# Low halves kept inside the words of the weights, chunk pairs split in one VectorE instruction, masked part moved to VectorE, and TensorE given filler matmuls in a six-layer fp32-accurate attention kernel

## The chip, the cores and the metric

One core of one Trainium2 chip runs the whole program. The metric is the device time of one execution in microseconds; the median of three runs is what stands for a kernel. Engines are named as in the profile: PE is TensorE (PEld its weight loads), DVE is VectorE, ACT is ScalarE, POOL is GpSimd, SP is SyncE, which issues the DMAs.

## The reference

The input is x, 2 x 1024 x 128 in fp32. Half a feed-forward block (an int4-rounded 128 x 128 weight plus a low-rank term) is added before and after a six-layer transformer. What takes the time is the transformer:

```python
smask[i, j] = (i & j) == 0                       # Sierpinski mask, 1024 x 1024
for each of 6 layers:                            # 16 heads of 8 columns
    q, k, v = h @ wq + bq, h @ wk + bk, h @ wv + bv
    scores = (q @ k.T) * scale * smask           # masked scores are 0, not -inf
    a = softmax(scores)                          # so masked keys still have weight exp(0 - max)
    h = ln(h + (a @ v) @ wo + bo)
    h = ln(h + gelu(h @ w1 + b1) @ w2 + b2)      # 128 -> 512 -> 128
```

Only pairs with i & j == 0 need a score. For all masked keys together one weight per query is enough (`em`, the exponential of minus the maximum): it multiplies a sum of values (`csum`) into the numerator and a count (`nm`) into the denominator.

## The kernel before, in words

**Phases.** The program is a chain of phases, one for each layer and batch element (12 with attention). A phase works on three things at once, software-pipelined: the attention of the current element (`cur`), the tail of the other element (`tb`: output projection, norms, MLP), and its next projections (`nxt`). A loop of five passes, two phases each, holds ten such full phases; the boundary at 437 us is one where a new pass begins, that at 566 us one within a pass.

**The order.** It is written out by hand. `FLOW` is a list of 78 positions: 4 sets of heads x 16 chunks, with 8 positions `("f1", i)` for the first MLP matmul put in at `AT_MLP`, and 6 `("end", i)`. Every engine walks the same list and, at each position, issues what the tables of places say (`AT_COMPACT`, `AT_OUTPUT`, ...). Every engine executes its own list strictly in order.

**Attention by chunks.** A chunk is up to 512 score columns of one set of heads, gathered from key groups that the mask leaves. Chunks 0 to 14 have 512 columns, chunk 15 has 96. For each chunk n, PE computes scores into `s2` (L741), ACT writes `probs = exp(...)` in fp32 (L1015), DVE writes `plo`, a bf16 array, as probs minus its high bf16 half (L1502, `split_weights`), and `LAG` = 4 positions later (`products()`) PE multiplies both halves with the values (`weigh`, L752 and L758), into the PSUM tile `sums`: 32 rows for the high values, 32 for the low ones and 32 for the denominator, hence values of 96 columns. `probs` and `plo` have `BUFS` = 9 buffers.

**Maxima.** The exact row maximum of each query is computed first, in two halves of 23 chunks each: PE (L722) into `s1`, DVE reduces (L1480, L1483, `reduce_max`). `START_1, STEPS_1` and `START_0, STEPS_0` spread them evenly. When the last of half 0 is reduced, `negate_max` (DVE L1491), `turn_max` (PE L787), `turned_max` (ACT L1031) and `row_maxima` (PE L796, ACT L1040) turn it into rows, and SP copies them by DMA into `qs` (L568). The first scores of the next phase (`second_pass(0, 0)`) wait for that DMA. A phase boundary is this chain.

**Masked part.** PE sums the values (L809), ACT takes the total and writes `csum` = total - sum (`masked_sums`, L1080 and L1082), ACT writes `em` (L1074). POOL clears em[:, 0], multiplies `csum` by `em` (L1239, `weigh_c`) and `em` by `nm` (L1244, `count_masked`), and near the end adds them to 96 rows of `den` (L1249, `add_den`) and `num` (L1254, `add_num`). DVE adds the last 32 rows (L1510, L1516, `take_sums`).

**Tail.** After the attention of a phase, in the next one: `compact_sums` (PE L823), `invert` and `ratio` (DVE), `output` (PE L837, L847), `add_product` with statistics (DVE L1547, L1347, L1350), the square root on POOL (L1184, L1185), `norm` (DVE L1556 for the first four tiles, ACT L1058 for the others), `turn` (PE L638), `turned` (ACT L1047), `mlp_1` (PE L865, fp32), gelu (ACT L1068), `mlp_2` (PE L875), and once more statistics, norm and turn.

## Time and profile before

| | |
|---|---|
| median of 3 runs | 1664.81 us (1662.22 to 1668.24) |
| profiled execution, its own time | 1663.48 us |
| span of the profile | 1661.7 us |
| PE, PEld busy | 78%, 60% |
| DVE busy | 77% |
| ACT, POOL busy | 58%, 26% |
| mean granted TensorE clock | 0.861 |

The span is the time from the first to the last instruction. Busy shares are averages over stages with different limits, so they don't say what bounds the kernel; the stretches do. The granted clock is 1.0 (2.4 GHz) or 0.5 (1.2 GHz) at any moment.

### The profile page before, as it was taken

How to read it: one execution, taken by the hardware profiler on the slowest of the kernel's cores; microseconds unless marked ns; L12 is line 12 of the kernel's file. 1: busy time of each engine (PE TensorE's matmuls, PEld its weight loads, DVE VectorE, ACT ScalarE, POOL GpSimd, SP SyncE). 2: the span in 40 equal slices, each digit the busy share in tenths (PEclk: the TensorE clock that was granted, in tenths of full speed). 3: DMA queues.
4: the chain of work that ended last, by engine and by line, in shares of the span. 5: the costliest groups of instructions: out<-in, count | busy, mean ns of one | idle time of the engine just before them, and what ended most of it. 6: DMA issues, size and time to landing. Idle time of an engine off the chain costs nothing.

```text
span 1661.7 us, 30716 instructions
## 1 busy us (share of the span) xinstructions
PE 1300.3 (78%) x10890; PEld 990.8 (60%) x10890; DVE 1276.7 (77%) x2498; ACT 962.0 (58%) x1739; POOL 437.6 (26%) x638
## 2 busy tenths in 40 slices
PE   3588788788788788788788777878868878888774
PEld 2256566666666666656656656656656666666554
DVE  6689769769769858768868957967976976976775
ACT  5366466556547557556655746655646655655641
POOL 7301421321322312302402312222132132131424
PEclk8679789789789789889979969979979978978886
DMA  3333303304303203212121230330330330320000
GB/s 80 81 66 89 66 1 68 66 1 89 68 1 67 56 12 71 50 36 51 26 59 25 65 67 5 65 66 1 88 67 1 68 66 1 88 62 1 2 29 26
DMA packets 62339, 78.93 MB, mean 47 GB/s; under 512 B 10248, under 2 KB 49176, under 8 KB 57308
## 3 DMA queue, kind: packets, MB, share of 16 engines
q1 hardware_dynamic: 62176, 76.79, 20.8%
q8 instruction: 98, 1.61, 0.4%
q14 instruction: 65, 0.53, 0.1%
HBM read 11.36 MB, written 2.10 MB: 8 GB/s over the span
## 4 chain that ended last, share of the span: by engine, by line
PE 48%; DVE 31%; issue 9%; ACT 7%; DMA 4%; SPq 1%; POOL 0%; DVEq 0%; ACTq 0%; POOLq 0%
DVE plo L1502 10%; PE sums L758 9%; PE s L865 6%; DVE mx L1483 6%; PE s L722 5%; PE s L741 5%; PE work L875 5%; DMA km<-xn 3%; PE sums L752 2%; ACT probs L1015 2%; DVE stats L1347 2%; PE work L823 2%; PE work L638 2%; PE work L809 2%; PE work L837 2%
## 5 line engine op out<-in xcount | busy, mean ns | idle before, releaser
L1015 ACT ACTIVATE probs<-s 128x512 f32<-128x512 f32 (+1 forms) x768 | 437.0, 575 | 379.7 <-PE s L741 368.4
L1502 DVE TENSOR_TENSOR plo<-probs 128x512 bf16<-128x512 f32 (+1 forms) x768 | 546.1, 727 | 113.5 <-ACT probs L1015 86.8
L1483 DVE TENSOR_REDUCE mx<-s 128x1 f32<-128x512 f32 (+3 forms) x600 | 346.4, 592 | 158.2 <-PE s L722 152.8
L741 PE MATMUL s<-qs,ks 128*128 128x128 f16 (+4 forms) x1584 | 314.4, 287 | 56.7 <-ACT probs L1015 36.0
L722 PE MATMUL s<-km,xq 68*128 68x128 f16 (+5 forms) x1584 | 233.3, 255 | 91.2 <-DVE mx L1483 69.4
L758 PE MATMUL sums<-probs,vbh 128*96 128x128 bf16 (+4 forms) x2208 | 290.8, 249 | 3.4 <-DVE plo L1502 2.7
L758 PE MATMUL sums<-plo,vbh 128*96 128x128 bf16 (+4 forms) x2208 | 284.2, 247 | 0.0
L722 PEld LDWEIGHTS s<-km,xq 68*128 68x128 f16 x1584 | 125.4, 119 | 200.3 <-DVE mx L1483 113.0
L758 PEld LDWEIGHTS sums<-probs,vbh 128*96 128x96 bf16 x2208 | 208.2, 137 | 45.9 <-issue 24.1
L758 PEld LDWEIGHTS sums<-plo,vbh 128*96 128x96 bf16 x2208 | 200.9, 137 | 2.3
L741 PEld LDWEIGHTS s<-qs,ks 128*128 128x128 f16 x1584 | 136.6, 106 | 102.6 <-ACT probs L1015 58.9
L1184 POOL TENSOR_SCALAR rstd<-mv 128x4 f32<-128x4 f32 (+1 forms) x58 | 15.6, 269 | 602.1 <-DVE mv L1350 601.8
L1295 POOL COPY vbh<-v_hl 32x128 bf16<-32x128 bf16 x192 | 92.2, 480 | 218.4 <-issue 180.9
L865 PE MATMUL s<-ht,w_sb 128*128 128x512 f32 x192 | 120.5, 717 | 11.8 <-ACT ht L1047 11.4
L875 PE MATMUL work<-w_sb,hid 128*128 128x128 f32 x768 | 101.4, 275 | 0.0
L638 PE MATMUL work<-ident_sb,xn 128*128 128x128 f32 x176 | 40.4, 372 | 69.8 <-DVE xn L1556 68.5
L1236 POOL MEMSET em<- 128x1 f32 x12 | 1.2, 98 | 354.0 <-ACT em L1074 354.0
L1047 ACT ACTIVATE ht<-work,tcols_sb 128x512 f32<-128x512 f32 x44 | 34.2, 777 | 103.0 <-PE work L638 103.0
L875 PEld LDWEIGHTS work<-w_sb,hid 128*128 128x128 f32 x768 | 93.5, 192 | 0.0
L1068 ACT ACTIVATE hid<-s,tcols_sb 128x512 f32<-128x512 f32 x96 | 65.8, 687 | 39.4 <-PE s L865 38.9
L1185 POOL TENSOR_TENSOR rstd<-rstd,mhalf 128x4 f32<-128x4 f32 (+1 forms) x58 | 83.5, 1440 | 4.8
L1286 POOL COPY vbh<-v_hl 32x128 bf16<-32x128 bf16 x192 | 74.7, 389 | 13.0 <-POOL vbh L1286 2.0
(144 smaller groups left out, 1871.1 us busy)
## 6 DMA issues: line engine op xcount, KB each, us to landing
ks<-hid SPq DMA_DIRECT2D x96, 256.0 KB, 4.2
xq<-hid SPq DMA_DIRECT2D x48, 256.0 KB, 4.1
ks<-k4lo SPq DMA_DIRECT2D x48, 256.0 KB, 3.7
qs<-q_hl SPq DMA_DIRECT2D x144, 64.0 KB, 2.9
km<-xn SPq DMA_DIRECT2D x24, 128.0 KB, 4.9
w_sb<-in_w SPq DMA_DIRECT2D x12, 256.0 KB, 3.5
rows_sb<-in_rows SPq DMA_DIRECT2D x6, 256.0 KB, 3.9
h<-in_x SPq DMA_DIRECT2D x2, 512.0 KB, 4.5
```

The costliest lines, as they stand in the source:

```text
L638: last = pe.transpose(dst[:, i * P:(i + 1) * P], xn[:, 4 * g + i, :], ident_sb[:])
L722: mm = pe.matmul(o, xq[0:MROWS, f // GB, f % GB:8 * QM * GB:GB], rhs, start=True, stop=True)
L741: mm = pe.matmul(dst if f == 0 else packed(dst, f, 5), ks[:, u, f, :, :].rearrange("p i j -> p (i j)"), rhs, start=True, stop=True)
L758: mm = pe.matmul(queries(dst[:, g * BANK:(g + 1) * BANK], f & 15, 4), lhs, packed(part, f & 15, 4), start=False, stop=True, skip_group_che ...
L865: pe.matmul(s2[:, i % 2, :], w1_sb[:, c * P:(c + 1) * P], ht[:, tb * T + g * BANK:][:, 0:BANK], start=True, stop=True).then_inc(S.f1_ready, 1)
L875: mm = pe.matmul(W.bank(("f2", g))[:, i * P:(i + 1) * P], hid[:, c, t * P:(t + 1) * P], w2_sb[:, c, :], start=False, stop=(c == HC - 1), s ...
L1015: act.activation(probs[:, ph.buffer(n), 0:used], s2[:, c % 2, 0:used], ACT.Exp, scale=SCALE).then_inc(S.p_ready, 1)
L1185: ins = pool.tensor_tensor(rstd[:, b, t], rstd[:, b, t], mhalf[:, t], ALU.pow)
L1286: pool.tensor_copy(dst, src).then_inc(S.vb3, 1)
L1295: pool.tensor_copy(dst, src).then_inc(S.vb01_lo, 1)
L1483: ins = dve.tensor_reduce(mx[:, s, g:g + k], s1[:, c % 2, at:at + k * n].rearrange("p (k n) -> p k n", n=n), AX_X, ALU.max)
L1502: dve.tensor_tensor(plo[:, ph.buffer(n), 0:used], w, high, ALU.subtract).then_inc(S.lo_ready, 1)
```

## The change

- `split_weights` runs at odd chunks only and covers two neighbouring buffers in one instruction (1,024 columns, or 608 with chunk 15). The low halves are written as bf16 into the low 16 bits of the same fp32 words, so `plo` goes away. `weigh` reads high and low as columns two elements apart. `BUFS` goes from 9 to 8.
- The values have 128 columns (32 zero ones) instead of 96, and `sums` is written in full.
- The masked part: ACT only takes the total (`masked_total`); DVE makes (sum - total) * em from PSUM in one instruction for each half (`weigh_masked`), em * nm (`count_masked`), the addition to 96 rows of `den`, and one subtraction of csum over all 128 rows of `num`. POOL only clears em[:, 0].
- `keep_busy(n)` issues n matmuls of 512 columns with a constant, 32-column stationary operand into rows 96 to 127 of `sums`, which nobody reads; `FILL` has 20 of them in a full phase.
- All places move: the maxima follow two written-out lists, `EVAC` is 3, `weigh` waits for its pair, the tail starts its output one position earlier.

```diff
-BUFS = 9
+BUFS = 8
-EVAC = 4
+EVAC = 3
-AT_MLP = (0, 11)
+AT_MLP = (0, 10)
-AT_COMPACT, AT_EXPAND, AT_OUTPUT = (0, 0), (0, 3), (0, 6)
-AT_MLP_2 = (0, 11)
-AT_PROJECT, AT_QUERIES, AT_KEYS = (1, 5), (1, 6), (1, 8)
-AT_MASKED, AT_EM, AT_WEIGH_C = (2, 5), (2, 8), (2, 11)
-AT_VALUES, AT_PLACE_0, AT_PLACE_1, AT_PLACE_2 = (3, 5), (3, 7), (0, 5), (1, 4)
-AT_ADD_DEN, AT_ADD_NUM = (3, 14), (3, 14)
-START_1, STEPS_1 = (0, 6), 23
-START_0, STEPS_0 = (2, 2), 28
+AT_COMPACT, AT_EXPAND, AT_OUTPUT = (0, 1), (0, 3), (0, 5)
+AT_MLP_2 = (0, 10)
+AT_PROJECT, AT_QUERIES, AT_KEYS = (1, 3), (1, 4), (1, 7)
+AT_MASKED, AT_EM, AT_WEIGH_C, AT_COUNT = (2, 10), (2, 6), (2, 10), (2, 15)
+AT_VALUES, AT_PLACE_0, AT_PLACE_1, AT_PLACE_2 = (3, 4), (3, 7), (0, 2), (1, 0)
+FIRST_1 = (8, 9, 10, 10, 11, 12, 13, 16, 17, 17, 18, 19, 19, 20, 20, 23, 24, 25, 25, 25, 25, 26, 29)
+FIRST_0 = (42, 43, 44, 45, 46, 47, 49, 50, 52, 53, 55, 57, 57, 59, 59, 60, 62, 63, 65, 67, 67, 70, 71)
+FILL = (...)   # 3 at position 2, 2 at 10, 2 at 39, 4 at 45, 3 at 53, 2 at 62, 2 at 71, 2 at 73
...
-            last = places[s, c] = max(at((s, c)) + LAG, end + EVAC + c // 2, last)
+            last = places[s, c] = max(at((s, c)) + LAG, at((s, c | 1)) + 1, end + EVAC + c // 2, last)
...
-        vbh = sb("vbh", [P, SETS, G, 96], BF16)
+        vbh = sb("vbh", [P, SETS, G, P], BF16)
-        plo = sb("plo", [P, BUFS, BANK], BF16)
...
+                def keep_busy(n):
+                    for _ in range(n):
+                        pe.matmul(sums[96:P, 0:BANK], mask7[:, 0:32], mask7[:].unsqueeze(1).to_broadcast([P, 4, P]),
+                                  start=False, stop=True, skip_group_check=True)
...
-                    pe.wait_ge(S.lo_ready, n + 1)
-                    high = w.bitcast(BF16).rearrange("p (n two) -> p n two", two=2)[:, :, 1]
-                    mm = weigh_with(vbh[:, u, :, :], (high, plo[:, ph.buffer(n), :]), sums[0:96, :], c)
+                    pe.wait_ge(S.lo_ready, n // 2 + 1)
+                    low, high = (w.bitcast(BF16).rearrange("p (n two) -> p n two", two=2)[:, :, i] for i in range(2))
+                    mm = weigh_with(vbh[:, u, :, :], (high, low), sums[:], c)
...
-                    used = sum(x[-1] for x in in_chunk(c))
-                    w = probs[:, ph.buffer(n), 0:used]
-                    high = w.bitcast(BF16).rearrange("p (n two) -> p n two", two=2)[:, :, 1]
-                    dve.tensor_tensor(plo[:, ph.buffer(n), 0:used], w, high, ALU.subtract).then_inc(S.lo_ready, 1)
+                    used = BANK + sum(x[-1] for x in in_chunk(c))
+                    k = ph.buffer(n - 1)
+                    w = probs[:, k:k + 2, :].rearrange("p b n -> p (b n)")[:, 0:used]
+                    halves = w.bitcast(BF16).rearrange("p (n two) -> p n two", two=2)
+                    dve.tensor_tensor(halves[:, :, 0], w, halves[:, :, 1], ALU.subtract).then_inc(S.lo_ready, 1)
...
                     if u == SETS - 1:
+                        dve.wait_ge(S.den_evac, SETS - 1)
+                        dve.tensor_tensor(den[0:96, :], den[0:96, :], em[0:96, :], ALU.add).then_inc(S.den_last, 1)
...
-                        dve.tensor_tensor(num[r, cur, :], num[r, cur, :], csum[r, :], ALU.add).then_inc(S.num_last, 1)
+                        dve.tensor_tensor(num[:, cur, :], num[:, cur, :], csum[:], ALU.subtract).then_inc(S.num_last, 1)
+                def weigh_masked(g):
...
+                    dve.scalar_tensor_tensor(csum[:, c], W.bank(key), total[:], em[:, c],
+                                             ALU.subtract, ALU.mult).then_inc(W.free(key), 1)
...
+                def count_masked():
+                    dve.tensor_tensor(em[:], em[:], nm[:], ALU.mult).then_inc(S.counted, 1)
...
-                    if cur is not None and place[0] in range(SETS):
+                    if cur is not None and place[0] in range(SETS) and place[1] % 2:
                         split_weights(*place)
```

In positions, before to after: compact 0 to 1; output 6, 7 to 5, 6; statistics of the first norm 7, 8 to 6, 7; its norms 9, 10 to 8, 9; first MLP matmul 11 to 10; statistics of the second norm 21, 23 to 20, 22; its norms 23, 25 to 22, 24; projections 29 to 32 to 27 to 30; negation of half 1 29 to 30, of half 0 69 to 72; row maxima of half 0 71, 72 to 74, 75.

## Rows read from the trace of the kernel before

**Rows 1.** Stretches of a full phase: length, busy us by engine, clock, DMA.

```profile
442.50:515.60 73.10, 59.57 (x422) 43.68 (x421) 50.06 (x114) 41.46 (x73) 14.29 (x28) 0.86 0.15 32
515.60:561.30 45.70, 38.26 (x408) 30.97 (x408) 44.35 (x73) 32.17 (x62) 10.71 (x15) 0.96 0.29 62
561.30:569.90 8.60, 6.21 (x66) 5.12 (x66) 3.96 (x6) 4.54 (x10) 7.25 (x7) 0.70 0.04 10
```

**Rows 2.** Stretches cut where the granted clock changes; columns as in rows 1.

```profile
465.70:472.50 6.80, 5.84 (x18) 3.22 (x19) 1.17 (x2) 6.31 (x12) 0.00 (x0) 0.50 0.00 0
564.70:581.70 17.00, 14.38 (x83) 10.58 (x82) 11.01 (x15) 6.00 (x11) 4.05 (x4) 0.50 0.62 134
```

**Rows 3.** Timeline of PE where the MLP starts, idle before in brackets.

```profile
465.04 0.66 PE L638 MATMUL work<-ident_sb,xn 128*128 128x128 f32 x4 [3.87 <-DVE xn L1556]
466.66 2.05 PE L865 MATMUL s<-ht,w_sb 128*128 128x512 f32 x2 [0.96 <-ACT ht L1047]
473.10 1.08 PE L865 MATMUL s<-ht,w_sb 128*128 128x512 f32 x2
```

**Rows 4.** Timeline of DVE around 535 us: start us, us, what.

```profile
533.96 2.45 DVE L1502 TENSOR_TENSOR plo<-probs 128x512 bf16<-128x512 f32 x1
540.66 1.28 DVE L1502 TENSOR_TENSOR plo<-probs 128x512 bf16<-128x512 f32 x2
```

**Rows 5.** Groups of DVE instructions, 515.6 to 561.3: count, busy us, mean ns.

```profile
L1502 DVE TENSOR_TENSOR plo<-probs 128x512 bf16<-128x512 f32 x34 | 25.7, 775 | 0.7 <-PE sums L758 0.5 <-ACT probs L1015 0.2
L1512 DVE TENSOR_TENSOR num<-sums,num 32x1024 f32<-32x1024 f32 x2 | 2.4, 1214 | 0.1
```

**Rows 6.** Instruction groups of the whole span, by shape.

```profile
L1244 POOL TENSOR_TENSOR em<-em,nm 128x1024 f32<-128x1024 f32 x12 | 29.5, 2458 | 0.9
L1448 DVE SCALAR_TENSOR_TENSOR q_hl<-work,acols_sb,q_hl 128x512 f16<-128x512 f32 x24 | 18.0, 748 | 4.3 <-ACT q_hl L999 4.1
L1005 ACT COPY xn<-k_hl 128x1024 f16<-128x1024 f16 x12 | 23.4, 1952 | 0.4
```

**Rows 7.** The chain of waits in order of time, at two phase boundaries.

```profile
432.43 0.32 DVE mneg L1491
...
436.85 1.98 DMA qs<-mrow
438.83 2.25 issue
...
562.35 0.32 DVE mneg L1491
...
564.48 1.24 PE sums L758 x16
```

**Rows 8.** Timeline at the second of them.

```profile
566.93 1.28 SPq L568 DMA_DIRECT2D qs<-mrow  x2
569.04 0.59 PE L741 MATMUL s<-qs,ks 128*128 128x512 f16 x1 [0.24 <-DMA qs<-mrow]
```

**Rows 9.** Timeline of DVE and POOL in the first norm, 455 to 465 us.

```profile
455.94 1.23 DVE L1480 TENSOR_REDUCE mx<-s 128x1 f32<-128x1024 f32 x1 [0.83 <-PE s L722]
459.60 0.66 DVE L1483 TENSOR_REDUCE mx<-s 128x1 f32<-128x512 f32 x1
460.18 1.57 POOL L1185 TENSOR_TENSOR rstd<-rstd,mhalf 128x4 f32<-128x4 f32 x1
463.87 1.11 DVE L1556 TENSOR_SCALAR xn<-h,mv,rstd 128x128 f32<-128x128 f32 x4
```

**Rows 10.** Timeline of PE in the stretch that DVE fills.

```profile
402.79 0.38 PE L722 MATMUL s<-km,xq 68*128 68x512 f16 x1
403.01 0.39 PE L758 MATMUL sums<-probs,vbh 128*96 128x256 bf16 x2
```

**Rows 11.** Groups of weight loads over the whole span.

```profile
L758 PEld LDWEIGHTS sums<-plo,vbh 128*96 128x96 bf16 x2208 | 200.9, 137 | 2.3
L741 PEld LDWEIGHTS s<-qs,ks 128*128 128x128 f16 x1584 | 136.6, 106 | 102.6 <-ACT probs L1015 58.9 <-issue 17.5 <-ACT hid L1068 9.1
```

More of the change, by code:

```diff
@@ L883, in run @@
                 for i, place in enumerate(FLOW):
+                    if cur is not None and tb is not None and nxt is not None:
+                        keep_busy(FILL[i])
                     if cur is not None and place[0] in range(SETS):
@@ L1074, in masked_weights, with masked_total @@
                     act.activation(em[:], mrow[:], ACT.Exp, scale=SCALE * MSCALE).then_inc(S.em_ready, 1)
[L1076 to L1083 removed]
+                def masked_total():
+                    W.filled(act, ("c", 0))
+                    act.copy(total[:], W.bank(("c", 0))[:, 0:1]).then_inc(S.total_ready, 1)
                 def take_values(g):
@@ L1103, in run @@
                             masked_weights()
[L1104 to L1105 removed]
+                        if place == AT_MASKED:
+                            masked_total()
                     for s in order:
```

64 lines of the change are left out of this document (22 added, 42 removed).

## The prediction

> **What bounds the kernel now.** I began with the busy shares (PE 78%, DVE 77%). Both engines have long idle times, so neither bounds the whole, and the phase has to be cut into stretches. Ten full phases of about 130 us make up most of the span. I took the one whose first scores are exponentiated at 442.5 us and cut it where its behaviour changes [rows 1].
>
> Stretch A, 442.5 to 515.6 us, is 73.1 us. PE is busy 59.6 and DVE 50.1 us of them: boundary work, first norm, MLP, second norm, projections. A chain of dependences through all engines sets it, and PE where the MLP is.
>
> Stretch B, 515.6 to 561.3 us, is bound by DVE: busy 44.35 of 45.7 us, against PE's 38.3.
>
> Stretch C, 561.3 to 569.9 us, is the boundary. DVE is busy 4.0 of 8.6 us. The chain of waits goes through the negated maxima, the transpose, ACT's copy, a chunk's weighing, the row matmuls and a DMA [rows 7].
>
> The clock is a second loss. It is at its lower level, 1.2 GHz, in some 30 us of a phase; the two large pieces are 17.0 us at the boundary, with PE busy 14.4, and 6.8 us at the MLP's start, with PE busy 5.8 [rows 2]. Before the second, PE had stood idle for 3.87 us, waiting for DVE's norm [rows 3].
>
> **The split in pairs, stretch B.** What counts is the distance of starts, not the duration, as DVE overlaps the end of one instruction with the next. Two splits of 512 in a row take 1.28 us from first start to last end [rows 4]; an undisturbed one lasts 0.68, so one costs 0.60 us of DVE. A 1,024-column operation lasts 1.21 [rows 5], with the same overlap of 0.08 it costs 1.13. A pair saves 2 x 0.60 - 1.13 = 0.07 us, so 32 pairs a phase save some 2 us, not the quarter that half as many instructions suggest. In B there are 36 splits before: 34 x 0.60 and two short ones of 0.16 (416 columns fewer at 1.04 ns, the slope between 512 and 1,024) make 20.7 us.
>
> To this comes disturbance by POOL. The mean of the 34 is 775 ns where undisturbed ones have 680, so 34 x 0.095 = 3.2 us are waits [rows 5]. One of 2.45 us shows where most of it sits [rows 4]: beside POOL's large multiplications of 2.4 us each [rows 6], which the change takes away. The Trainium skill ("SBUF — State Buffer", section "Who interferes with whom") says that a VectorE instruction with two SBUF inputs and a GpSimd instruction that reads SBUF exclude each other. The trace agrees, 2.45 against 0.68 us; by that rule the longer pairs would also hold POOL's small copies of the values for longer.
>
> What DVE gets in B: (sum - total) * em for two banks, nearest row 0.75 us for a scalar_tensor_tensor of 512 from PSUM [rows 6], 0.70 each with some overlap; em * nm of 1,024 columns, 1.2 us. Together 2.6 us. And since half 0 is negated at position 72 instead of 69, the splits of chunks 13 to 15 of the last set (2 x 0.60 + 0.16 = 1.4 us) now stand ahead of it.
>
> Up to the negation that is 20.7 + 3.2 = 23.9 us before. After: 20 pairs, 17 x 1.13 and three of 608 columns at 1.13 - 0.43 = 0.70, is 21.3, less 0.6 for one chunk that was split ahead of B before, and 2.6: 23.3 us. B gains 0.6 at best; one POOL copy in the way more eats that, so I take 0.3. Bounds: -1 and +2. ACT loses two evictions and POOL four large operations, neither on the path.
>
> **The boundary, C.** There are two kinds. Where a loop pass begins, the negation starts at 432.43, the row DMA at 436.85 takes 1.98 us, and then PE issues nothing for 2.25 us more: 8.65 us to 441.08 [rows 7]. Within a pass it is 562.35 to 569.04, 6.7 us, of which the DMA has 2.1 [rows 8]; chunk 14 is weighed at 1.2 GHz between the two row matmuls, for 1.24 us [rows 7]. After the change chunk 14 is weighed while ACT copies, and the row matmuls come last: negation 0.3, transpose 0.3, copy 1.0, matmuls and chunk 15 1.1, ACT's last cast 0.6, so 3.3 us, then the DMA 2.1: 5.4 us. It gains 1.3 us at one kind, and at the other 8.65 - 5.4 = 3.2 if the 2.25 us, which begin when PE is through with the phase, then lie beside the DMA. Mean 2.2 us. The tail on DVE (den for 96 rows, den, num, csum over 128 rows, 4 x 1.25 us, against 3 x 1.25) lies beside the DMA and the first exponentials; without that cover the new one would cost 1.25 us. The compact sums come after the second score matmul instead of the first, 0.4 us later in the tail's chain, but exponentials and splits begin sooner. What was POOL's, and ahead of the last denominators, now waits in DVE's order alone.
>
> **The norms, A.** Before, DVE reduces two banks (starts 455.94, 1.14 us) and splits a chunk (0.60) before it can add the output projection. Then, between the statistics, ready at 459.6, and the norm, it has a reduction, a split, the second add with its statistics (1.9), a reduction and a split. The norm starts at 463.87, though POOL's root ended at 461.75 [rows 9]. After the change the maxima start at position 8 instead of 6, so no reduction stands in this chain, and one pair split (1.13) stands between: 459.6 + 1.13 + 1.9 = 462.65. That is 1.2 us, and at most 1.74 for what stood ahead of the add: 3.0 us. In the second norm two reductions fewer, and four splits become two pairs, 1.3 us at most by the same prices; I take 1.0. But 13 reductions instead of 10 now follow the MLP: minus 1.0.
>
> **The clock.** No row shows a filler. Nearest is a 512-column matmul, whose successor starts 0.22 us later [rows 10]: 20 are 4.4 us of PE per phase at 2.4 GHz, 8.8 at 1.2. Eleven stand in B, where PE has 7.4 us free; two stand beside ACT's cast at position 10, three at position 2 where PE waits for the inverse, four at the end. I cost them at nothing; with that cover gone they cost 4.4 us. What they bring: the first MLP pair takes 2.05 us at 1.2 GHz and a later one 1.08 at 2.4 [rows 3]. The 6.8 us with 5.84 of PE work [rows 2] would shrink by 2.9 at the full clock; the shorter idle time ahead and the fillers get me half, 1.5. At the boundary 14.4 us of PE work could shrink by 7, but the wait for the DMA stays and has no filler in it, so I take 1.0. Bounds of both together: 0 and 9.9.
>
> **Values of 128 columns.** Loads of 96 columns last 137 ns, of 128 columns 106 [rows 11]. With all 368 loads a phase on the path this would be 11 us; but two 256-column matmuls with 96-column loads take the same 0.23 us as one of 512, so loads hide, save at the few small ones. I take 0, and keep 1 us for the better case. The Trainium skill ("TensorE: Matmul & The Clock Gate", section "Weight-path perf modes — Fast Weight Load (FWL) and DoubleRow") has a fast load that is on only with 128 columns and no fp32. The trace agrees in direction, 106 against 137 ns.
>
> **The low halves in place.** No row of DVE writes every second 16-bit word. From below: no cost. From above: a strided 16-bit copy on ACT takes 1.95 us for 1,024 columns [rows 6], against DVE's 1.21 for as many [rows 5], so nearly double. PE already reads every second word for the high halves, and these chunks keep the pace of 0.23 us, so I take no cost.
>
> **Sum.** Per full phase: B 0.3, C 2.2, norms 3.0 + 1.0 - 1.0, clock 2.5: 8.0 us, 80 in ten phases. The two others have no fillers: 2 us together. The profiled execution took 1663.5 us, 1.8 above its span and 1.3 under the median. 1663.5 - 82 + 1.3 = 1583 us.
>
> **Rivals.**
> - *The clock comes back for most of the phase, and the small loads count.* For it: each large fall follows an idle time of PE. With 4 us more of the clock's bound: 1543 us. Chance 0.15.
> - *The reordering brings nothing; freed time turns into other waits.* Then B and half of C are left, 1.4 us a phase: 1650 us; with a few fillers in the way, no change. Against: the norm's delay is plain in the timeline. Chance 0.15, a third of it within 0.3%.
> - *Slower: writing every second 16-bit word costs DVE.* 20 pairs stand in the stretch that DVE bounds. It decides from 1.13 + 8.0 / 20 = 1.53 us a pair on. At twice the price, 2.26, B grows by 22.6 us, 14.6 net, 146 in ten phases: 1811 us. Against: only an ACT row speaks for it. Chance 0.07.
> - *Slower: the fillers stand in the way.* PE runs in order, so a filler ahead of a score matmul delays the exponential behind it. At 1.2 GHz all 20 cost 8.8 us, more than the 8.0 gained: 1671 us. It decides when under a tenth is covered. Chance 0.05.
>
> My forecast has 0.58, with a range of its own from 1555 to 1620. Faster: 0.58 + 0.15 + 0.10 = 0.83. Same (0.3% is 5 us, about what the runs can tell apart): 0.05. Slower: 0.12. The range over the cases is 1535 to 1655; the slower ones lie above.
>
> **What would show it.** DVE splits of 1.21 us for a pair, 384 in all, none of 2 us; POOL's busy time down by about 115 us; a mean clock over 0.88; no reduction between the output projection and the first norm; 5.4 us from negation to the first score matmul at every boundary; a stretch B as long as before. A pair over 1.53 us, a B that grows, or a clock that stays at 0.86 would make the prediction wrong.

## The result and the profile after

The changed kernel takes 1639.07 us (median of 4 runs, 1634.54 to 1644.44), the kernel before on the same chip 1664.05 us (4 runs). The ratio is 0.9854, with a 95% interval of 0.9837 to 0.9871: 25 us faster, where the forecast was 82. The span went from 1661.7 to 1636.8 us, the mean granted clock from 0.861 to 0.896.

The page of the changed kernel, span, busy shares and granted clock:

```profile
span 1636.8 us, 29861 instructions
...
PE 1302.5 (80%) x11031; PEld 911.0 (56%) x11090; DVE 1284.0 (78%) x2162; ACT 951.0 (58%) x1715; POOL 350.2 (21%) x590
...
PEclk8578899898989989979989989989989998989886
```

DVE is as busy as before (1276.7 us then) with 336 fewer instructions. Its splits take 503.6 us in all instead of 558.1 (sums of durations), but the masked part has come to it, 2.7 us a phase in stretch B and 1.2 at the phase's end. The three stretches of the full phase that answers to [rows 1], cut at the first exponential, at that of chunk (1, 9), at the negation of half 0 and at the next phase's first exponential; columns as there:

```profile
448.10:516.20 68.10, 58.19 (x415) 40.91 (x417) 49.21 (x101) 40.68 (x73) 15.86 (x28) 0.90 0.18 39
516.20:567.70 51.50, 43.41 (x460) 30.22 (x460) 47.31 (x60) 33.24 (x64) 9.16 (x17) 0.97 0.26 55
567.70:574.00 6.30, 2.95 (x45) 2.26 (x45) 4.21 (x6) 3.17 (x4) 0.00 (x0) 0.96 0.03 7
```

The kernel before, with B ended at the negation too (rows 1 end it 1.1 us sooner):

```profile
515.60:562.40 46.80, 38.26 (x408) 30.97 (x408) 45.45 (x75) 32.79 (x63) 11.74 (x16) 0.96 0.28 60
562.40:569.90 7.50, 6.21 (x66) 5.12 (x66) 2.86 (x5) 3.92 (x8) 6.21 (x6) 0.65 0.04 12
```

A is shorter by 5 us and C by 1.2, but B, which was to stay as it was, is 4.7 us longer. DVE's busy time in it rose by 1.9 us and its idle time by 2.8. The same cuts in all ten full phases, taken from the starts of those four instructions, give these means in us (before / after):

| | A | B | C | phase |
|---|---|---|---|---|
| before | 74.23 | 46.80 | 8.62 | 129.65 |
| after | 68.56 | 51.91 | 6.42 | 126.89 |
| forecast gain | 5.5 | 0.3 | 2.2 | 8.0 |
| measured gain | 5.7 | -5.1 | 2.2 | 2.8 |

Ten phases gave 27.6 us. The rest of the program lost 2.8: the start went from 83.94 to 86.29 us, the phase without a tail from 97.25 to 105.42, the end from 184.0 to 176.2.

DVE's groups in stretch B of the changed kernel (516.2 to 567.7), to be set against [rows 5]; count, busy us, mean ns, idle time before and its releaser:

```profile
L1480 DVE TENSOR_TENSOR probs<-probs 128x1024 bf16<-128x1024 f32 x17 | 23.0, 1360 | 1.7 <-ACT probs L1020 1.3
...
L1480 DVE TENSOR_TENSOR probs<-probs 128x608 bf16<-128x608 f32 x3 | 2.6, 865 | 0.1
...
L1504 DVE SCALAR_TENSOR_TENSOR csum<-work,total,em 128x512 f32<-128x512 f32 x2 | 1.5, 745 | 0.6 <-ACT total L1084 0.6
...
L1510 DVE TENSOR_TENSOR em<-em,nm 128x1024 f32<-128x1024 f32 x1 | 1.2, 1226 | 0.0
...
L1458 DVE TENSOR_REDUCE mx<-s 128x1 f32<-128x1024 f32 x1 | 1.2, 1224 | 1.0 <-PE s L726 1.0
```

The masked part costs the 2.7 us that were forecast. A pair lasts 1,360 ns, where the prediction had 1,210. Counted from each start to the next, or to its own end if that is sooner, the splits of B take 24.1 us (mean of ten phases, 20 pairs of 1.20) against 25.1 before (37 single ones of 0.68).

The chain of waits at the boundary inside a pass, which answers to [rows 7] and [rows 8]:

```profile
568.24 0.19 PE s L791
...
568.45 1.01 ACT mturn L1036
...
569.50 0.45 PE s L800 x8
...
569.98 0.59 ACT mrow L1045
...
570.66 0.59 ACT mrow L1045
...
571.27 1.87 DMA qs<-mrow
573.14 0.24 issue
573.38 0.96 PE s L745 x2
```

From the negation at 567.74 to the first score matmul it is 5.64 us, and no weighing stands between the row matmuls any more. In the mean it is 5.6 us where no new pass begins (6.8 before) and 6.2 at the four boundaries where one begins (8.8 before); the forecast was 5.4 at each. The first norm, DVE's timeline, for [rows 9]:

```profile
458.58 1.38 DVE L1480 TENSOR_TENSOR probs<-probs 128x1024 bf16<-128x1024 f32 x1
460.13 0.69 DVE L1541 TENSOR_TENSOR h<-work,rows_sb 128x512 f32<-128x512 f32 x1 [0.17 <-PE work L850]
...
463.49 1.36 DVE L1480 TENSOR_TENSOR probs<-probs 128x1024 bf16<-128x1024 f32 x1 [1.35 <-ACT probs L1020]
464.74 0.69 DVE L1541 TENSOR_TENSOR h<-work,rows_sb 128x512 f32<-128x512 f32 x1
...
466.66 1.08 DVE L1550 TENSOR_SCALAR xn<-h,mv,rstd 128x128 f32<-128x128 f32 x4
```

The norm starts 18.6 us after the phase's first exponential (448.02) instead of 21.4. In the mean of ten phases it is 18.4 instead of 22.4, so 4.0 us sooner (forecast 3.0), and the second norm starts at 47.8 instead of 54.0. The pieces at the lower clock, cut where the granted clock changes, for [rows 2]:

```profile
447.20:457.40 10.20, 9.72 (x35) 6.73 (x37) 5.71 (x8) 4.26 (x10) 0.00 (x0) 0.50 0.79 171
467.70:471.10 3.40, 3.30 (x8) 1.50 (x9) 2.44 (x3) 1.68 (x4) 2.29 (x3) 0.50 0.00 0
...
573.50:580.30 6.80, 6.80 (x26) 4.88 (x25) 4.41 (x6) 1.76 (x4) 0.00 (x0) 0.50 0.79 176
```

The pieces at the two boundaries, 17.0 us each before, are 10.2 and 6.8 us long, and the one at the MLP has 3.4 us instead of 6.8.

### The profile page after: what moved, and what is told of

Read it like the earlier page. It is cut to its first block, busy times and chain, and to the rows that moved or that the text cites. A ratio compares the mean times of both kernels' runs of the same rounds, so it can differ in the third digit from the quotient of the medians.

```text
span 1636.8 us, 29861 instructions
## 1 busy us (share of the span) xinstructions
PE 1302.5 (80%) x11031; PEld 911.0 (56%) x11090; DVE 1284.0 (78%) x2162; ACT 951.0 (58%) x1715; POOL 350.2 (21%) x590
## 4 chain that ended last, share of the span: by engine, by line
PE 47%; DVE 30%; ACT 10%; issue 5%; DMA 5%; SPq 2%; POOL 1%; DVEq 0%; ACTq 0%; POOLq 0%
DVE probs L1480 10%; PE sums L762 7%; DVE mx L1461 7%; PE s L868 6%; PE s L745 5%; PE work L878 5%; PE s L726 5%; DMA km<-xn 4%; PE work L840 3%; ACT probs L1020 3%; PE sums L687 2%; PE work L813 2%; DVE stats L1325 2%; PE work L826 2%; PE work L636 2%
## 5 line engine op out<-in xcount | busy, mean ns | idle before, releaser
L1480 DVE TENSOR_TENSOR probs<-probs 128x1024 bf16<-128x1024 f32 (+1 forms) x384 | 501.6, 1312 | 99.8 <-ACT probs L1020 80.8
L1461 DVE TENSOR_REDUCE mx<-s 128x1 f32<-128x512 f32 (+3 forms) x600 | 335.0, 596 | 132.2 <-PE s L726 124.0
L762 PE MATMUL sums<-probs,vbh 128*128 128x128 bf16 (+3 forms) x4405 | 407.0, 232 | 26.7 <-DVE probs L1480 18.7
L762 PEld LDWEIGHTS sums<-probs,vbh 128*128 128x128 bf16 x4416 | 286.5, 99 | 103.4 <-ACT probs L1020 31.4
L726 PE MATMUL s<-km,xq 68*128 68x128 f16 (+5 forms) x1584 | 219.2, 253 | 67.0 <-DVE mx L1461 35.8
L745 PEld LDWEIGHTS s<-qs,ks 128*128 128x128 f16 x1584 | 125.3, 99 | 129.2 <-issue 79.2
L1273 POOL COPY vbh<-v_hl 32x128 bf16<-32x128 bf16 x192 | 105.9, 551 | 306.2 <-issue 270.3
L1185 POOL TENSOR_SCALAR rstd<-mv 128x4 f32<-128x4 f32 (+1 forms) x58 | 30.2, 521 | 601.4 <-DVE mv L1328 601.0
L1264 POOL COPY vbh<-v_hl 32x128 bf16<-32x128 bf16 x192 | 79.3, 413 | 11.8
L840 PE MATMUL work<-ident_sb,ht 128*128 128x128 f32 x384 | 76.1, 280 | 4.0 <-DVE num L1534 3.9
L756 PE MATMUL sums<-probs,vbh 128*128 128x512 bf16 x144 | 47.7, 428 | 30.0 <-issue 17.6
L1491 DVE TENSOR_TENSOR num<-sums,num 32x1024 f32<-32x1024 f32 x48 | 58.3, 1214 | 16.9 <-ACT num L1026 16.2
```

What stands on the lines that cost most here:

```text
L726: mm = pe.matmul(o, xq[0:MROWS, f // GB, f % GB:8 * QM * GB:GB], rhs, start=True, stop=True)
L745: mm = pe.matmul(dst if f == 0 else packed(dst, f, 5), ks[:, u, f, :, :].rearrange("p i j -> p (i j)"), rhs, start=True, stop=True)
L762: mm = pe.matmul(queries(dst[:, g * BANK:(g + 1) * BANK], f & 15, 4), lhs, packed(part, f & 15, 4), start=False, stop=True, skip_group_che ...
L840: pe.matmul(bank[:, t % 4 * P:(t % 4 + 1) * P], ht[:, (tb * TB + t) * P:][:, 0:P], ident_sb[:], start=first, stop=False, skip_group_check= ...
L1264: pool.tensor_copy(dst, src).then_inc(S.vb3, 1)
L1273: pool.tensor_copy(dst, src).then_inc(S.vb01_lo, 1)
```

## The experiments

All but the first row were timed in 5 rounds beside the kernel before on the same chip; the ratio is to that kernel, with its 95% interval. A, B, C are means over ten full phases as above, in us, of the one profiled execution. That one can lie off the median: above it by 6 us in before_fillers, 7 in early_keys_masked_narrow, 4 in singles_in_place and 3 in early_and_keys_first, below it by 5 in before_new_order.

| | median us | ratio | A | B | C |
|---|---|---|---|---|---|
| after | 1639.07 | 0.9854 [0.9837, 0.9871] | 68.56 | 51.91 | 6.42 |
| no_fillers | 1657.82 | 0.9959 [0.9946, 0.9972] | 69.39 | 52.81 | 6.48 |
| values_96 | 1649.64 | 0.9911 [0.9894, 0.9928] | 69.69 | 51.82 | 6.42 |
| pairs_contiguous_96 | 1652.59 | 0.9938 [0.9913, 0.9963] | 70.88 | 51.40 | 6.55 |
| singles_in_place | 1718.32 | 1.0308 [1.0285, 1.0332] | 76.36 | 51.96 | 6.52 |
| before_fillers | 1659.09 | 0.9967 [0.9949, 0.9986] | 73.65 | 48.43 | 8.09 |
| before_pairs | 1697.19 | 1.0198 [1.0183, 1.0214] | 78.74 | 45.84 | 8.18 |
| before_new_order | 1786.06 | 1.0744 [1.0720, 1.0767] | 76.70 | 56.54 | 7.03 |
| before_order_pairs | 1693.80 | 1.0186 [1.0166, 1.0206] | 69.93 | 52.60 | 9.25 |
| keys_first | 1628.01 | 0.9770 [0.9754, 0.9786] | 68.80 | 50.82 | 6.50 |
| early_maxima | 1624.39 | 0.9759 [0.9733, 0.9786] | 68.14 | 50.42 | 7.26 |
| early_and_keys_first | 1606.98 | 0.9667 [0.9642, 0.9692] | 67.95 | 49.37 | 7.26 |
| masked_narrow | 1630.45 | 0.9805 [0.9786, 0.9825] | 68.96 | 50.77 | 6.65 |
| early_keys_masked_narrow | 1592.09 | 0.9568 [0.9549, 0.9587] | 68.10 | 48.28 | 7.14 |
| early_keys_count_late | 1608.61 | 0.9663 [0.9646, 0.9680] | 68.84 | 48.05 | 7.27 |

### One part of the change undone

**no_fillers**

```diff
-FILL = (0, 0, 3, ...)
+FILL = (0,) * 78
```

> The changed kernel without its 20 filler matmuls. Measured of the changed kernel: 1639 us; from the first exponential to that of chunk (1, 9) 68.6 us (before 74.2), from there to the negation of half 0 51.9 us (before 46.8), boundary 6.4 (before 8.6). Theory 'the clock made the tail shorter': 1655 to 1665 us, mean clock back to about 0.87, first stretch 2 to 4 us longer. Theory 'the order made it shorter, the fillers stand in the way of scores': 1625 to 1639 us, first stretch unchanged, second one 1 us shorter.

The fillers are worth 1.05% of the time before, 17 us, or 1.8 us a phase, half of it in A and half in B. Without them the mean clock is 0.857, no higher than before the change (0.861), so the whole rise to 0.896 comes from them. They are not free everywhere: two of them stand at position 39, ahead of the scores of set 1's last chunk, and there they delay an exponential (shown under stretch B).

**values_96**

```diff
-        vbh = sb("vbh", [P, SETS, G, P], BF16)
+        vbh = sb("vbh", [P, SETS, G, 96], BF16)
...
-                    mm = weigh_with(vbh[:, u, :, :], (high, low), sums[:], c)
+                    mm = weigh_with(vbh[:, u, :, :], (high, low), sums[0:96, :], c)
```

> The changed kernel with values of 96 columns, nothing else. Theory 'wider values bring nothing': 1639 us within 3, loads of 137 ns instead of 99. Theory 'the faster loads are part of the gain': 1650 us or more, and the longer time in stretches where PE sets the pace (MLP's start, second norm).

The weight loads of the values in values_96 (whole span: count, busy us, mean ns) and, below them, in the changed kernel:

```profile
L762 PEld LDWEIGHTS sums<-probs,vbh 128*96 128x96 bf16 x4416 | 345.6, 126 | 83.6 <-ACT probs L1020 35.4 <-issue 26.5
```

```profile
L762 PEld LDWEIGHTS sums<-probs,vbh 128*128 128x128 bf16 x4416 | 286.5, 99 | 103.4 <-ACT probs L1020 31.4 <-issue 29.1
```

27 ns a load, and 0.57% of the time, 10 us, nearly all of it in A (1.1 us a phase). The two norms start within some 0.1 us of where they do in the changed kernel, so the loss comes after the second of them; which loads are on the path there was not looked into. I had taken 0. By the Trainium skill ("TensorE: Matmul & The Clock Gate", section "Weight-path perf modes — Fast Weight Load (FWL) and DoubleRow") the fast load wants 128 columns; the runs agree, and here it is worth having even for 32 columns of zeros.

**pairs_contiguous_96** gives the pairs a `plo` of their own again, and makes room for it with values of 96 columns, so it is compared with values_96.

```diff
+        plo = sb("plo", [P, BUFS, BANK], BF16)
...
+                    ph.buffer_free(dve, n)
...
-                    dve.tensor_tensor(halves[:, :, 0], w, halves[:, :, 1], ALU.subtract).then_inc(S.lo_ready, 1)
+                    low = plo[:, k:k + 2, :].rearrange("p b n -> p (b n)")[:, 0:used]
+                    dve.tensor_tensor(low, w, halves[:, :, 1], ALU.subtract).then_inc(S.lo_ready, 1)
```

> The changed kernel with the low halves of a pair written to a contiguous bf16 array again, values of 96 columns to make room for it. To be compared with values_96. Theory 'the strided write costs': a pair lasts 1.22 us instead of 1.36 and costs 1.13; 32 pairs x 0.12 = 3.8 us less a phase of DVE, 20 of them in the bound stretch: 20 to 25 us under values_96. Theory 'the pair is long because both inputs lie in SBUF and POOL copies beside it': still 1.36, no change.

DVE's pairs over the whole span, contiguous here:

```profile
L1484 DVE TENSOR_TENSOR plo<-probs 128x1024 bf16<-128x1024 f32 x336 | 412.4, 1230 | 125.3 <-ACT probs L1022 96.1 <-issue 13.7 <-PE sums L763 8.0
```

and in place in the changed kernel:

```profile
L1480 DVE TENSOR_TENSOR probs<-probs 128x1024 bf16<-128x1024 f32 x336 | 460.5, 1375 | 98.7 <-ACT probs L1020 80.6 <-issue 13.1
```

Writing every second 16-bit word costs 145 ns per 1,024 columns, 12%, far from the doubling of the slower rival. In B the 20 pairs take 21.9 us instead of 24.1, from start to start. But taking 48 us of splits off DVE does not speed the kernel up: 0.9938 against 0.9911, with intervals that overlap. Against values_96, B gains 0.4 us and A loses 1.2, and ahead of its pairs DVE idles for 125.3 us instead of 98.7 in the changed kernel. So 2.2 us less of splits bring B 0.4. This is not the write alone: with its own `plo` a split also waits for a free buffer (`buffer_free` in the edit), and the mean clock is 0.881 instead of 0.898. What A loses is therefore open.

**singles_in_place** has one split per chunk, in place, in the new order.

```diff
-                    used = BANK + sum(x[-1] for x in in_chunk(c))
-                    k = ph.buffer(n - 1)
-                    w = probs[:, k:k + 2, :].rearrange("p b n -> p (b n)")[:, 0:used]
+                    used = sum(x[-1] for x in in_chunk(c))
+                    w = probs[:, ph.buffer(n), 0:used]
```

> The changed kernel with one split per chunk again, still in place. Theory 'writing every second 16-bit word costs 0.13 ns a column': a split of 512 columns lasts 0.75 us instead of 0.68 and costs 0.67 of DVE, two of them 1.34 against the pair's 1.24; the second stretch grows by 1 to 2 us, 1650 to 1660 us in all. Theory 'what is long is the pair, by waiting for its second exponential': a single one lasts 0.68, idle time of DVE in the second stretch falls from 4.5 to 2 us a phase, and the kernel takes 1615 to 1630 us.

4.6% above the changed kernel, and B is the same to 0.05 us: all of the loss is in A, 7.8 us. DVE's waits by the line waited for (us in total, times, longest), singles_in_place:

```profile
DVE probs L1479 <- ACT probs L1020: 157.5, 128, 7.4
```

and the changed kernel:

```profile
DVE probs L1480 <- ACT probs L1020: 80.8, 98, 7.3
```

A split is a wait for ACT in DVE's list, which it executes in order. With one at every position it stands ahead of each link of the tail (adds, statistics, norms); in pairs it does so at half of them. The norms show it: the first starts 22.3 us into the phase instead of 18.4, the second 54.0 instead of 47.8. In B the single splits take 25.0 us instead of 24.1, so the work saved is small. That pairs take waits out of the tail's way is what they are worth in this order. The clock, 0.853 instead of 0.896, is lost with it, and no run parts the two.

### One part of the change alone

**before_fillers** puts `keep_busy` and `FILL` into the kernel before, nothing else.

> The kernel before with the 20 fillers at the same positions, nothing else. Without them the changed kernel took 1657.8 instead of 1639.1 us, at a clock of 0.857 instead of 0.896. Theory 'fillers hold the clock and cost nothing': clock 0.89 or more, 1640 to 1650 us. Theory 'they are worth only where they were tuned for, elsewhere they stand in the way': 1660 to 1680 us with a clock that rises all the same.

5 us over 12 runs that spread from 1649.58 to 1668.56, at clocks from 0.882 to 0.902: the clock comes back, but little time with it. The profiled execution took 1665.52 us and so doesn't show the gain. In it A and C gain 0.6 and 0.5 us and B loses 1.6, all of it by the first exponential of set 3 (27.96 us after the cut instead of 26.35). Nine of the fillers stand on that way, so here they are in the way of scores. In the new order the same fillers bring 17 us.

**before_pairs**

```diff
-BUFS = 9
+BUFS = 8
...
-            last = places[s, c] = max(at((s, c)) + LAG, end + EVAC + c // 2, last)
+            last = places[s, c] = max(at((s, c)) + LAG, at((s, c | 1)) + 1, end + EVAC + c // 2, last)
...
-                    if cur is not None and place[0] in range(SETS):
+                    if cur is not None and place[0] in range(SETS) and place[1] % 2:
```

with the contiguous pair of pairs_contiguous_96, and PE's wait for it.

> The kernel before with splits in pairs (contiguous low halves, 8 buffers), nothing else. Theory 'a pair saves DVE work and DVE bounds the second stretch': pairs of 1.23 us that cost 1.09 to 1.13, second stretch 46.8 to 45.5 us, 1645 to 1655 us. Theory 'a pair waits for two exponentials and gives the work back as idle time': DVE's idle time in the second stretch rises from 1.4 to 3 us or more, second stretch 47 us or more, 1664 us or more. If pairs also take waits out of the tail's chain, the first stretch falls by 1 us or more.

Here pairs do what I had costed: B, where DVE works almost without a break, gains 1.0 us. But A loses 4.5, and the kernel is 2% slower. The first norm starts 23.5 us into the phase (22.4 before) and the second at 56.5 (54.0), so half of the loss comes after the norms. What causes it was not looked into; the first split of a phase starts 4.9 us after its first exponential instead of 2.8.

**before_new_order** takes the places of the tail, the projections and the maxima (`FIRST_1`, `FIRST_0`, `EVAC`, most `AT_...`), and a wait of POOL for its own last addition that the changed kernel also has, with single splits into `plo` and the masked part on POOL at its old places.

> The kernel before with the new places of the tail, of the projections and of the maxima, and EVAC 3; single contiguous splits, masked part on POOL, no fillers, 96 columns. Theory 'the order alone shortens the tail' (the prediction's step): first stretch 74.2 to 71 us, second 46.8 to 50 or more, 1655 us or so. Theory 'the new order needs the pairs, since a split of its own at even positions puts a wait ahead of the tail's links on DVE': first stretch 75 us or more, as in the run with single splits in place, 1700 us or more.

The largest effect of all, and a loss: 7.4%, B 9.7 us longer. The new places without pairs are far worse than the old ones. Yet the first norm starts at 20.0 us instead of 22.4, and the second at 52.2 instead of 54.0: the places do help the norms by themselves, as forecast. The loss comes behind them, 4.3 us by the end of A, and in B.

**before_order_pairs** is both of these edits together.

> The kernel before with the new places (which alone gave 1786 us) and with the splits in pairs into their own buffer (which alone gave 1697 us), values of 96 columns, no fillers, the masked part still on POOL. Theory (the order was laid out for pairs: at every other position DVE is free of a wait for an exponential, and only then do the new places help): far under both, stretch A 70 to 72, B 50 to 53, 1660 to 1685 us. Rival (the two costs add, 122 and 33 us over the kernel before): 1800 to 1820 us.

Not the sum of both costs (122 + 33 us) but 30: A is 69.9 us, 4.3 less than before the change. Between this kernel and pairs_contiguous_96 lie the fillers and the masked part's move to DVE, and 41 us. Of these 29 lie in the ten phases, and 27 of them at the boundary, C 9.25 against 6.55 (A and B together differ by 0.25 us a phase); 12 lie outside. The timeline shows what the boundary's are. DVE in before_order_pairs:

```profile
578.83 2.44 DVE L1505 TENSOR_TENSOR plo<-probs 128x608 bf16<-128x608 f32 x1
581.19 2.35 DVE L1492 SCALAR_TENSOR_TENSOR mneg<-mx,masks_sb 128x64 f16<-128x64 f32 x1
```

and POOL at the same time:

```profile
578.27 2.35 POOL L1249 TENSOR_TENSOR den<-den,em 96x1024 f32<-96x1024 f32 x1
580.70 2.77 POOL L1254 TENSOR_TENSOR num<-num,csum 96x1024 f32<-96x1024 f32 x1
```

The negation of 64 columns, 0.32 us in [rows 7], takes 2.35 beside POOL's addition, in all ten phases, and the short split before it 2.44 where the contiguous one of 608 columns takes 0.78 in pairs_contiguous_96. Both are ahead of the next phase's first scores. The move of the masked part to DVE, which I had booked as a cost of 2.6 us in B, also takes these additions away from there. It needs the meeting of both: in before_new_order and before_pairs, with the same additions on POOL, no negation takes over 0.31 us. No run moves the masked part alone.

### Where stretch B went

Means over ten phases, us after the exponential of chunk (1, 9):

| | first maximum of half 0 | first exponential of set 3 | negation |
|---|---|---|---|
| before | 9.11 | 26.35 | 46.80 |
| after | 11.14 | 28.95 | 51.91 |
| keys_first | 10.02 | 27.63 | 50.82 |
| early_maxima | 11.09 | 29.12 | 50.42 |
| early_and_keys_first | 10.08 | 28.08 | 49.37 |
| masked_narrow | 11.54 | 29.32 | 50.77 |
| early_keys_masked_narrow | 10.04 | 28.04 | 48.28 |
| early_keys_count_late | 10.04 | 28.05 | 48.05 |

2.0 us are lost by the first maximum of half 0, 0.6 more by the first exponential of set 3, 2.5 more by the negation.

**keys_first.** The maxima of half 0 need the keys' DMA (`km`). SP's queue in the changed kernel, then in keys_first, each around its chunk (1, 9) (516.16 and 508.94):

```profile
517.88 1.31 SPq L566 DMA_DIRECT2D qs<-mrow  x2
519.59 1.35 SPq L559 DMA_DIRECT2D xq<-hid  x2
520.99 1.22 SPq L603 DMA_DIRECT2D km<-xn  x1
```

```profile
507.62 1.53 SPq L559 DMA_DIRECT2D xq<-hid  x2
509.19 1.04 SPq L603 DMA_DIRECT2D km<-xn  x1
510.28 1.70 SPq L604 DMA_DIRECT2D km<-xn  x1
512.03 1.35 SPq L566 DMA_DIRECT2D qs<-mrow  x2
```

The keys are ready 3.6 us sooner than before the change (the copy to `kperm` ends 3.54 us ahead of the cut, formerly 0.10 behind it), as the projections were moved up by two positions. But in SP's list their transfer stands behind the one of half 1's row maxima, which now comes 4.2 us later, as half 1's maxima were moved back. So it is issued at +4.6 us instead of +2.6. The edit puts the row maxima behind the keys, and sets the mark, for which SP waits before it clears the semaphores of the phase before, two positions earlier:

```diff
-MARK = 33
+MARK = 31
...
-                if cur is not None:
-                    maxima_rows(S, 1, 0)
...
                     sp.dma_start(km[0:64, 1, :], kperm[64:P, :]).then_inc(S.km_in, 16)
+                    if cur is not None:
+                        maxima_rows(S, 1, 0)
```

> The changed kernel with SP's order changed: the two transfers of the permuted keys go ahead of the transfer of half 1's row maxima, and the phase mark stands at position 31 instead of 33. In the changed kernel the keys are ready 3.5 us before chunk (1, 9)'s exponential and their transfer is issued 4.6 us after it, behind the row maxima; the first reduction of half 0 starts 11.1 us after it (before: 9.1). Theory 'SP's queue makes the keys late': that reduction starts at 9 us or sooner, the second stretch falls from 51.9 to 49.5 to 50, and the kernel takes 1612 to 1622 us. Theory 'DVE and ACT pace this stretch anyway': the reduction comes sooner, the negation does not, 1639 us within 4.

It gives 11 us, less than I expected: the transfer starts 4.4 us sooner, the first maximum only 1.1, the negation 1.1. The keys are not all that holds the first maximum: it stands two positions behind set 2's first exponential, and this comes at 7.4 to 7.5 us in both kernels, where it came at 5.9 before the change.

**early_maxima.** ACT in the changed kernel ahead of the negation:

```profile
562.05 0.61 ACT L1136 COPY vbh<-v_hl 32x128 bf16<-32x128 bf16 x2
562.68 0.60 ACT L1020 ACTIVATE probs<-s 128x512 f32<-128x512 f32 x1
563.31 0.61 ACT L1136 COPY vbh<-v_hl 32x128 bf16<-32x128 bf16 x2
563.94 0.60 ACT L1020 ACTIVATE probs<-s 128x512 f32<-128x512 f32 x1
```

A position takes 1.26 us there, an exponential and two copies of values with no idle time of ACT between, and the negation stands three positions later than before. The edit puts the maxima of half 0 back on their old places:

```diff
-FIRST_0 = (42, 43, 44, 45, 46, 47, 49, 50, 52, 53, 55, 57, 57, 59, 59, 60, 62, 63, 65, 67, 67, 70, 71)
+FIRST_0 = (42, 43, 44, 45, 46, 48, 49, 50, 51, 52, 54, 55, 56, 57, 59, 60, 61, 62, 63, 65, 66, 67, 68)
```

> The changed kernel with the maxima of half 0 on the places that they had before: the last group at position 68 instead of 71, so the negation stands at 69 and not at 72 in DVE's order. Theory (three positions of 1.26 us, paced by ACT's exponential and its two copies of values, have moved from behind the negation to ahead of it, and that is 2.5 us of what stretch B lost): B becomes 48.5 to 49.5 us, C grows from 6.4 by 1 us or so as the last weighings come back into it, and a full phase gains 1.5 us: 1620 to 1627 us. Rival (the places only share out the same work, which is then done behind the negation): B shrinks by as much as C grows, 1636 to 1642 us. Second rival (the maxima are denser now and push splits back): B keeps 51 us and the time is 1640 to 1650 us.

B gains 1.5 us, of which C takes back 0.8; the phase gains 1.1, the ratio falls by 0.95%, and the mean clock rises from 0.896 to 0.913. The time is in the theory's range and both rivals are out, but B was to gain 2.4 at least. What C takes back is at one kind of boundary: where a new pass begins it goes from 6.8 to 8.8 us, inside a pass from 6.1 to 6.3. The early negation gives up over half of the 3.3 us that the change had won at the first kind.

**early_and_keys_first** has both edits.

> The same early places for the maxima of half 0, and the keys' transfers ahead of the row maxima in SP's queue, as in keys_first (1628 us). Theory (the two losses of stretch B lie at its two ends and add up): B 47 to 48.5 us, 1608 to 1617 us. Rival (what the keys' transfer gives at the start is taken by the same chain as the early negation gives, since both act by the start of half 0's maxima): no better than keys_first, 1625 to 1632 us.

1606.98 us: the two add up, though B is longer than expected. The same phase:

```profile
436.00:504.20 68.20, 59.02 (x419) 40.72 (x417) 48.87 (x100) 40.66 (x72) 15.85 (x28) 0.90 0.16 35
504.20:553.60 49.40, 41.75 (x432) 29.28 (x431) 46.52 (x60) 32.44 (x61) 8.03 (x14) 0.97 0.27 57
553.60:559.90 6.30, 4.93 (x73) 3.39 (x73) 3.69 (x6) 3.92 (x8) 1.25 (x4) 1.00 0.02 6
```

This is the fastest complete kernel, 3.3% under the one before and nearly 2% under the changed one.

**masked_narrow**

```diff
+                    c = slice(g * BANK, g * BANK + 8)
-                    dve.scalar_tensor_tensor(csum[:, c], W.bank(key), total[:], em[:, c],
+                    dve.scalar_tensor_tensor(csum[:, c], W.bank(key)[:, 0:8], total[:], em[:, c],
...
-                    dve.tensor_tensor(em[:], em[:], nm[:], ALU.mult).then_inc(S.counted, 1)
+                    dve.tensor_tensor(em[:, 0:8], em[:, 0:8], nm[:, 0:8], ALU.mult).then_inc(S.counted, 1)
```

> Leaves out most of the masked part: (sum - total) * em and em * nm are done on 8 columns instead of 512 and 1,024, so DVE is spared 2.5 of 2.72 us of work in stretch B of every phase, and nothing else changes. If DVE's work sets stretch B, as the prediction had it: B 49.4 us, 25 us over ten phases, 1613 to 1617 us. Rival (DVE now idles for 4.5 us in B, and ACT's positions, the keys' transfer and the place of the negation set its length): B gives back under 1 us, 1630 to 1637 us.

With 2.1 us less of work on DVE (0.6 instead of 2.7), B shrinks by 1.1 and DVE's idle time in it grows from 4.5 to 5.8. Half of the work was beside something else, so B is no longer bound by DVE alone. B lies between the theory and the rival, the time in the rival's range.

**early_keys_masked_narrow** is the same on early_and_keys_first.

> early_and_keys_first (1607 us, stretch B 49.37 us) with (sum - total) * em and em * nm on 8 columns only, so most of the masked part is left out: 2.2 us of DVE less in B. On the changed kernel that gave only 1.1 us back, as DVE's idle time grew. Theory (there the late keys and the late negation, not DVE, set a part of B; with both mended DVE sets it again): B 47.1 to 47.6 us, as short as before the change (46.8), 1586 to 1592 us. Rival (half of any work taken from DVE is lost in waits in this order, whatever the rest): B 48.3 us, 1596 to 1600 us.

B shrinks by 1.1 us again, not by 2.2: the rival, by B. The median, 1592 us, is 15 us lower and lies between the two ranges; the two profiled executions are 11 us apart, as the ten phases are. The loss in waits stays when the keys and the negation are mended.

**early_keys_count_late** leaves nothing out and moves em * nm behind the negation.

```diff
-AT_MASKED, AT_EM, AT_WEIGH_C, AT_COUNT = (2, 10), (2, 6), (2, 10), (2, 15)
+AT_MASKED, AT_EM, AT_WEIGH_C, AT_COUNT = (2, 10), (2, 6), (2, 10), ("end", 1)
```

> early_and_keys_first with em * nm (1.2 us on DVE) moved from the end of set 2 to behind the negation of half 0, where DVE waits for the row maxima's DMA. Nothing is left out. Theory (B is bound by DVE again and the boundary has room): B loses 1.2 us, C stays at 7.3, 1593 to 1599 us. Rival (the tail on DVE, now five long instructions, outlasts the DMA and holds back the first splits of the next phase): B minus 1.2, C or A plus 1, 1604 to 1609 us.

The one instruction of 1.2 us, moved away, shortens B by 1.3 us, as much as all three made narrow. So em * nm, at the end of set 2, is paid in full, and the two csum instructions, four positions earlier, would lie in waits; that is the difference of two runs, and no run narrows them alone. It doesn't make the kernel faster, 1608.61 us: A is 0.9 us longer, as the rival has it. DVE's tail is now five instructions of 1.22 us, and the first split of the next phase starts 3.3 us after the first exponential instead of 2.6 (mean of ten phases). The work is only moved from one bound stretch to another.

**The first positions of B.** Set 2's first exponential comes 7.5 us after the cut instead of 5.9. Two things that stand there can be seen. ACT's second cast of half 1's row maxima, 3.3 us ahead of the cut before the change, now lies behind it, and the exponential of chunk (1, 10) comes 1.76 us after the cut instead of 0.49:

```profile
517.27 0.58 ACT L1045 CAST mrow<-s 64x512 f16<-64x512 f32 x1 [0.51 <-PE s L800]
518.10 0.60 ACT L1020 ACTIVATE probs<-s 128x512 f32<-128x512 f32 x1 [0.25 <-ACT mrow L1045]
```

And two fillers stand ahead of the scores of set 1's last chunk, for which ACT waits, in PE's timeline and then in ACT's:

```profile
522.15 0.60 PE L687 MATMUL sums<-mask 128*32 128x512 bf16 x2
522.68 0.22 PE L745 MATMUL s<-qs,ks 128*128 128x64 f16 x2
```

```profile
523.00 0.25 ACT L1020 ACTIVATE probs<-s 128x96 f32<-128x96 f32 x1 [0.54 <-PE s L745]
```

The runs part them. Set 2's first exponential comes at 7.5 us with the fillers and 7.1 without (no_fillers), and at 6.3 with and 5.9 without in the old order (before_fillers, before): the two fillers cost 0.4 us. With single splits it comes at 6.6 (singles_in_place) instead of 7.5 with pairs, and at 6.1 (before_new_order) instead of 7.0 (before_order_pairs): pairs cost 0.9, as a pair waits for the later of two exponentials. The kernels with single splits have the cast at the same place and still come to 6.1 and 6.6, so it alone is not the cause. No run takes the cast back.

## Why the prediction was wrong

The direction and the mechanisms at the norms and at the boundary were right, and the mean clock rose as forecast. The size was not right: 1583 forecast, 1639 measured, 56 us apart. The range over all cases (1535 to 1655) held it, the forecast's own (1555 to 1620) did not. Of the signs that the prediction named against itself one came true: "a B that grows".

**The step that failed** is the term for stretch B: "I take 0.3", with bounds of -1 and +2. It measured -5.1 us a phase, which over ten phases is 54 of the 56 us. It failed in two ways.

First, in its sizes. The splits of B were to go from 23.9 to 20.7 us (21.3 less the 0.6 of one chunk); they went from 25.1 to 24.1. A split of a pair costs 1.20 us in the mean from start to start, the three short ones included, not 1.07 (21.3 / 20). Nearly all of it is the write to every second 16-bit word, which the prediction had put at nothing: the same 20 pairs written contiguously take 21.9 us. "None of 2 us" holds in the full phases, where the longest pair of B takes 1.51; the two over 2 us (the longest 2.90) stand in the last phase, outside the ten, beside POOL's operations of 1,024 columns. The masked part was costed rightly. All of DVE's work together grew by 2.0 us instead of shrinking by 0.3 to 0.6. But these sizes can't be the main part, as pairs_contiguous_96 takes 2.2 us of splits back and shortens B by 0.4.

Second, in its method, which cost more. I summed DVE's instructions because DVE was busy 97% of B, and read the new order as if B would stay bound that way. DVE's idle time in B rose from 1.4 to 4.5 us. The diff says where: half 1's maxima later, so their DMA later in SP's queue, with the keys' transfer behind it (1.1 us by keys_first); and the negation three positions later, in positions that ACT paces at 1.26 us (1.5 us by early_maxima). I had counted the three positions as 1.4 us of DVE's splits, and had not followed the keys' transfer past the moved one at all. With em * nm (1.3 us by early_keys_count_late, a cost that the prediction had booked) these make 3.9 of the 5.1. The other 1.2 is not settled. Its place is likely the first positions of B, where 1.6 us are lost by set 2's first exponential, 0.9 of them by pairs and 0.4 by two fillers. But single splits, which come to that point sooner, have the same B in the end (51.96), so what these 1.6 us cost at the negation no run shows.

**Right in size.** C: forecast 2.2, measured 2.2. By kind it is 1.5 at the five boundaries inside a pass and 3.3 at the four where a new pass begins, forecast 1.3 and 3.2; the last one, where the loop ends, gains 1.2. A: forecast 5.5 (norms 3.0 net, clock 2.5), measured 5.7. Of these 4.0 us are gained by the first norm, 6.2 by the second, and 0.5 are lost behind it (forecast 1.0 lost there). The clock's term was 25 us over ten phases, for fillers and shorter waits of PE together; the fillers measured 17, and the shorter waits alone raised no clock (0.857 in no_fillers).

**Right by cancelling.** That A came out so near was partly luck. The values' 128 columns were taken as 0 and bring 1.1 us a phase there; the fillers bring 0.8, where 2.5 were booked for the clock. The 3.8 that are left, against 3.0 for the norms, belong to the places and pairs together, and not, as I had it, to the maxima's places with pairs a detail: the places alone bring the first norm 2.3 us forward, but lose more behind the norms, and each alone makes the kernel slower (before_pairs 2%, before_new_order 7.4%).

**Small.** What lies outside the ten phases was to gain 2 us and lost 2.8. The 5.4 us from negation to the first score matmul measured 5.6 and 6.2. POOL's busy time fell by 87 us, not 115: the four large operations of a phase went (117 us), but its copies of the values became slower (551 and 413 ns, formerly 480 and 389; 18 us), and its small operations for the norms take 11 us more.

**The rivals.** The faster one, at 1543 us, is out. The slower one on in-place writes is excluded at 12% of duration: the pair costs 1.20 us where that rival needed 1.53. The one that fillers stand in the way of scores is out for the kernel as a whole, which they make 17 us faster, but what it describes happens at position 39 and costs 0.4 us a phase. "The reordering brings nothing; freed time turns into other waits" came nearest with 1650 us: the waits were real, but in B, where it had none, while A brought what was forecast.

## What to carry to other kernels

An engine that is busy for 97% of a stretch binds it in the order in which it was seen, and perhaps in no other: here its idle time in the stretch went from 1.4 to 4.5 us. When a change moves work, list for every moved step what its queue now has ahead of it (here a DMA queue served in order, and an engine that sets the pace of a position), before summing the busy engine's instructions. Parts of a change that were laid out for one another can't be priced one by one: try them alone and in pairs.

## What the runs showed of the hardware

- DVE's subtraction of 1,024 fp32 columns takes 1,230 ns when it writes contiguous bf16 and 1,375 when it writes every second 16-bit word of its own input; for 512 columns in place 742 ns (singles_in_place).
- A 64-column DVE instruction with two SBUF inputs takes 2.35 us instead of 0.2 to 0.3 when it meets one POOL addition of 96 x 1,024 (ten times in before_order_pairs). With the masked part on POOL the contiguous pairs average 1,358 ns (before_order_pairs), without it 1,230 (pairs_contiguous_96).
- 32 zero columns in the stationary operand (96 to 128, bf16) shorten a load from 126 to 99 ns, and the program by 10 us, 0.6%.
- 20 filler matmuls of 512 columns a phase raise the mean granted clock from 0.857 to 0.896 and give 17 us net of their own time. In the old order they raise it from 0.861 to 0.88 to 0.90 and give 5 us.
